# Order of the head in a two-layer field-product kernel: products ahead of the low part of h, weight splits first, low products one item later

## The edit

- GpSimd splits one tile of chunk 2's layer 0, item (0, 2, 0), where it split none.
- ScalarE rounds all four weight groups of layer 1 ahead of chunk 0, and its work of chunk 0 has an order of its own.
- GpSimd takes the low parts of all four weight groups ahead of the items.
- VectorE makes the second half of chunk 1's layer 0 products ahead of the low part of h, and the squares of chunk 2 one item earlier.
- TensorE runs the low products of item (1, 0, 1) between the first passes and the low products of item (0, 2, 0).

```diff
-L0_POOL_LOWS = [0, 0, 0, 1, 0, 1, 0, 1, 0, 1, 0, 1, 0, 1, 1, 0]
+L0_POOL_LOWS = [0, 0, 1, 1, 0, 1, 0, 1, 0, 1, 0, 1, 0, 1, 1, 0]
@@ ScalarE
             sums0(0, 0)
             sums0(0, 1)
-
-            for c in range(CHUNKS):
+            high_w1(2)
+            high_w1(3)
+
+            relu_h(1)
+            fetch_a(2)
+            high((1, 0, 1))
+            sums0(1, 0)
+            squares(2)
+            high((0, 2, 0))
+            square_highs(2)
+            high((1, 0, 2))
+            fetch_p(1, 0)
+            sums0(1, 1)
+            high((1, 0, 3))
+
+            for c in range(1, CHUNKS):
                 high((1, c, 0))
-                if c == 0:
-                    high_w1(2)
-                if c > 0:
-                    fetch_p(c, 1)
+                fetch_p(c, 1)
...
                 high((1, c, 1))
-                if c == 0:
-                    high_w1(3)
@@ GpSimd
+            for i in range(GROUPS):
+                low_w1(i)
             for item in ORDER:
-                if item[0:2] == (1, 0):
-                    low_w1(item[2])
@@ VectorE
             second_products(0)
+            second_products(1)
             low_h()
-            second_products(1)
...
-                if ORDER[n - 3][0] == 0 and ORDER[n - 3][1] > 1:
+                if before == (0, 2, 0):
+                    low_squares(2)
+                elif ORDER[n - 3][0] == 0 and ORDER[n - 3][1] > 2:
                     low_squares(ORDER[n - 3][1])
@@ TensorE
             for item in ORDER[2:]:
                 wait_bank(item)
                 floats(item, highs(item))
+                if item == (1, 0, 1):
+
+                    continue
+                if item == (0, 2, 0):
+                    lows((1, 0, 1))
                 lows(item)
```

More of the change, by code:

```diff
@@ L352, in _ @@
                     sums0(c + 1, 1)
-                if c > 0:
-                    relu1(c - 1)
+                relu1(c - 1)
                 if c + 2 < CHUNKS:
@@ L359, in _ @@
                     fetch_p(c + 1, 0)
-                if c + 2 > 1 and c + 2 < CHUNKS:
+                if c + 2 < CHUNKS:
                     squares(c + 2)
                 high((1, c, 3))
-                if c + 2 > 1 and c + 2 < CHUNKS:
+                if c + 2 < CHUNKS:
                     square_highs(c + 2)
```

## The program it belongs to

```python
def _cin_forward(inputs, Ws, bs):          # inputs (1024, 32, 64), W0 (128, 32*32), W1 (128, 64*32)
    x0 = inputs
    h = inputs
    finals = []
    for i in range(2):
        z = einsum('bhd,bmd->bhmd', h, x0).reshape(batch, H * M, dim)
        out = relu(einsum('bcd,oc->bod', z, Ws[i]) + bs[i][None, :, None])
        if i == 0:
            h = out[:, :64, :]
            finals.append(out[:, 64:, :])
        else:
            finals.append(out)
    return jnp.sum(jnp.concatenate(finals, axis=1), axis=-1)
```

## Baseline

| what | value |
|---|---|
| median time of 3 runs | 264.34 us |
| time of the profiled execution | 264.44 us |
| its span, slowest core (all cores 261.1 to 262.6) | 262.6 us |
| TensorE (PE) busy | 250.0 us, 95% |
| VectorE (DVE) busy | 230.3 us, 88% |
| ScalarE (ACT) busy | 235.0 us, 89% |
| GpSimd (POOL) busy | 234.5 us, 89% |
| mean granted TensorE clock | 0.998 to 1.000 |

### One profiled run, no edit

How to read it: one execution, slowest core, us unless ns; L and a number is a source line. 1 busy time by engine, 2 the same in 40 slices (tenths; PEclk the granted TensorE clock), 3 DMA queues, 4 the chain that set the end, 5 groups by cost and what they waited for, 6 DMA issues and landing times.

```text
span 262.6 us, 3076 instructions; the slowest of 8 cores (261.1 to 262.6 us)
## 1 busy us (share of the span) xinstructions
PE 250.0 (95%) x905; PEld 170.5 (65%) x905; DVE 230.3 (88%) x204; ACT 235.0 (89%) x486; POOL 234.5 (89%) x84
## 2 busy tenths in 40 slices
PE   1997889999999999999999999999999999999994
PEld 1443356675867767685867768586776758587772
DVE  1567988899999999999999999999999999988951
ACT  3685999999999999999999999999999999998921
POOL 1561999999999999998999899998999999899980
PEclk9999999999999999999999999999999999999999
DMA  6999329294662929476482828557381846043000
GB/s 140 310 266 275 84 62 219 92 208 142 135 226 65 223 88 200 149 153 203 107 224 70 228 98 183 176 126 235 77 234 61 190 162 147 13 99 71 0 0 10
DMA packets 12593, 37.76 MB, mean 144 GB/s; under 512 B 1440, under 2 KB 2016, under 8 KB 10784
## 3 DMA queue, kind: packets, MB, share of 16 engines
q1 hardware_dynamic: 12272, 37.20, 53.1%
q10 hardware_dynamic: 224, 0.23, 0.4%
q0 software_dynamic: 80, 0.13, 0.2%
HBM read 21.73 MB, written 0.10 MB: 83 GB/s over the span
## 4 chain that ended last, share of the span: by engine, by line
ACT 39%; issue 20%; PE 17%; POOL 12%; DVE 5%; DMA 4%; SPq 1%; ACTq 1%; DVEq 0%; POOLq 0%
ACT zh L286 11%; POOL zl L391 10%; ACT out L304 8%; ACT p_ps L316 7%; ACT zh L289 4%; PE out L596 4%; DMA w1f<-w 4%; PE out L583 3%; PE out L615 3%; PE out L582 3%; DVE sq L438 3%; ACT r L322 3%; ACT h L298 2%; DVE p_ps L460 2%; POOL w1l L381 2%
## 5 line engine op out<-in xcount | busy, mean ns | idle before, releaser
L391 POOL TENSOR_TENSOR zl<-z,zh 128x1536 fp32r<-128x1536 f32 (+2 forms) x70 | 223.7, 3247 | 10.7 <-ACT zh L286 10.2
L455 DVE TENSOR_TENSOR z<-p_ps,q_sb 128x1536 f32<-128x1536 f32 (+1 forms) x63 | 121.4, 1928 | 3.8 <-PE out L596 3.0
L286 ACT ACTIVATE zh<-z 128x1536 fp32r<-128x1536 f32 (+2 forms) x70 | 95.1, 1368 | 4.1 <-DVE z L455 3.9
L582 PE MATMUL out<-zh,w1h 128*128 128x512 f32 x185 | 73.2, 396 | 1.5 <-ACT zh L286 1.5
L583 PE MATMUL out<-zh,w1l 128*128 128x512 f32 x185 | 73.1, 395 | 0.0
L615 PE MATMUL out<-zl,w1h 128*128 128x512 f32 x185 | 61.4, 439 | 1.0 <-POOL zl L391 1.0
L615 PEld LDWEIGHTS out<-zl,w1h 128*128 128x128 f32 x185 | 34.7, 188 | 17.8 <-issue 8.9
L596 PE MATMUL out<-z,w0f 128*128 128x512 f32 x98 | 44.3, 592 | 0.0
L582 PEld LDWEIGHTS out<-zh,w1h 128*128 128x128 f32 x185 | 34.8, 188 | 11.3 <-issue 3.3
L583 PEld LDWEIGHTS out<-zh,w1l 128*128 128x128 f32 x185 | 34.8, 188 | 8.3
L304 ACT ACTIVATE out<-out,small_sb 64x64 f32<-64x64 f32 x128 | 35.1, 274 | 0.4
(11 more groups left out here) (59 smaller groups left out, 195.4 us busy)
## 6 DMA issues: line engine op xcount, KB each, us to landing
q_sb<-spread SPq DMA_DIRECT2D x14, 1280.0 KB, 9.6
p_sb<-h SPq DMA_DIRECT2D x60, 256.0 KB, 4.0
w1f<-w SPq DMA_DIRECT2D x4, 256.0 KB, 9.4
q_sb<-spread SPq DMA_DIRECT2D x1, 768.0 KB, 7.6
q_sb<-spread SPq DMA_DIRECT2D x1, 512.0 KB, 9.0
p_sb<-w SPq DMA_DIRECT2D x2, 128.0 KB, 5.6
p_sb<-w SPq DMA_DIRECT2D x1, 256.0 KB, 5.9
p_sb<-picks ACTq DMA_DIRECT2D x1, 160.0 KB, 3.0
```

What stands on the lines that cost most here:

```text
L286: nc.scalar.activation(zh[:, slot(item), some], z[:, slot(item), some], ACT.Copy).then_inc(zh_ready, 1)
L391: nc.gpsimd.tensor_tensor(zl[:, slot(item), some], z[:, slot(item), some], zh[:, slot(item), some].bitcast(F32), ALU.subtract).then_inc(zl ...
L455: nc.vector.tensor_tensor(z[:, slot(item), 0:n], p.unsqueeze(1).to_broadcast([P, n, N]), q[:, 0:n], ALU.mult).then_inc(z_ready, 1)
L582: nc.tensor.matmul(bank(item), wh[j], zh[:, slot(item), j], start=opens(item, j), stop=False)
```

## On the chip

About level: a run takes 0.43% less time than it did.

| | before | after |
|---|---|---|
| median of 7 runs each | 264.44 us | 263.41 us |
| ratio of the times | | 0.9957, 95% interval 0.9945 to 0.9969 |
| profiled execution, its time | 264.44 us | 264.0 us |
| its span, slowest core (all cores) | 262.6 us (261.1 to 262.6) | 262.2 us (260.1 to 262.2) |

The kernel is faster by 0.43%, about 1.1 us. Disturbed runs are left out of the ratios, so a ratio can differ a little from that of two medians.

A forecast was written before the change was run, and what follows sets the result against it. The prediction took GpSimd's queue as first gate and ScalarE's idle time as second: 1.26 us less some 0.3 leaves 0.95, below GpSimd's 1.3, so 264.34 - 0.95 = 263.4 us, range 262.5 to 264.3 us.

The forecast's parts named there:

- TensorE, freed of its waits, would next wait for GpSimd: Behind the head: TensorE gains more than GpSimd's 1.3 us at first, then waits for GpSimd's low parts.
- the cap that its sum went by: From the head to 68 us: ScalarE's idle time, 1.26 us less about 0.3 us, leaves 0.95 us of gain.
- Before the head's end 0.36 us of TensorE's wait comes off: Head: VectorE's second half products move ahead of the low part of h, removing TensorE's 0.36 us wait for them.
- It is swallowed at the landing of chunk 2's fields: Head: the 0.36 us is lost again, as ScalarE copies chunk 2's fields only when their transfer lands, 23.00 us.
- GpSimd gains 1.3 us, 2.6 off and 1.3 for the tile: Behind 25 us: two weight passes leave GpSimd's queue, 1.31 + 1.30 us; an added low part costs about 1.3 us.
- ScalarE is the second gate; it can come forward only by its idle time of 1.26 us, less 0.3: Until 68 us: ScalarE has 1.26 us idle, some 0.3 us spent waiting for VectorE; once full, the offset stays.
- 0.95 us: Whole kernel: the predicted gain, ScalarE's 1.26 us of idle time less some 0.3 us of waiting for VectorE.
- The loss that was feared by its order: ScalarE's added work delays third item's inputs past 1.26 us idle: 0.5 us later, 264.8 us; slower by over 0.2%: 0.08.
- The square product no longer costs 1.04 us: Square product at 34.07 us, behind the head: TensorE's wait of 1.04 us for it goes away.

## Looking back

### Why the prediction was right, and where it was not

The predicted 263.4 us is the measured time (263.41 us), and that TensorE, freed of its waits, would next wait for GpSimd was right. But three of its steps were wrong, and the cap that its sum went by was not the one that set most of the outcome.

**The main cause.** TensorE has no idle time in the long middle, so what counts is what it stands still for behind the head. Times here count from ScalarE's rounding of item (1, 0, 1), which ends the head, and are medians of the eight cores. The new order of the squares and low products brings TensorE 2.44 us earlier to item (1, 0, 2). GpSimd, which needs 3.46 us an item where TensorE needs 2.95, then makes it wait, and at item (1, 1, 1) 1.35 us are left. These are GpSimd's own advance of 0.83 us (low parts done at 20.69 instead of 21.52 us) and the slack of 0.52 us that TensorE had left it there. The squares of chunk 3, no earlier than before, take another 0.10 us. To the kernel's end it is 1.12 us. The full gain needs both parts: with the weight passes moved alone the kernel took 264.47 us against 264.48; with the new order alone it was faster by 0.16%, 0.4 us, and TensorE 0.52 us earlier at item (1, 1, 1), the bare slack; with the new order and the tile but without the weights moved it was slower by 0.17%, and TensorE 0.54 us later there, since GpSimd was 1.06 us later; with all, faster by 0.43%.

**"Before the head's end 0.36 us of TensorE's wait comes off": wrong.** The profile put TensorE's gap down to VectorE's products. In the changed kernel they are done 5 us ahead (at 14.6 us, on the core whose gap ends at 20.04 us), and the gap of 0.35 us is still there, without a releaser. With VectorE's order undone it is 0.36 us. It stands where TensorE goes from the products of h in the short format back to float32 ones; what makes it was not tried. The releaser was only the engine that had signalled last.

**"It is swallowed at the landing of chunk 2's fields": true of the core read, not of the kernel.** That row had 2.04 us of waiting for the transfer. On five of the eight cores before, ScalarE copied the fields 0.7 us after the start of chunk 1's relu, its own duration, without waiting; there 0.36 us could have counted, had they come off.

**"GpSimd gains 1.3 us, 2.6 off and 1.3 for the tile": right sign, wrong terms.** The first of the two weight passes stood in a hole: without it GpSimd waited 1.41 us for ScalarE's next rounding. The tile filled this hole, so it cost nothing: with the tile taken back the ratio to the kernel before was 0.9953, the whole change's 0.9957. What counts is the second weight pass, which took the 1.2 us between the low parts of items (1, 0, 2) and (1, 0, 3). GpSimd's advance was 0.83 us and not 1.3, mainly because a wait of 0.33 us for ScalarE's rounding of item (1, 0, 3) stands in the pass's place. Two errors of one size, a saving too large and a cost that was none, nearly cancelled.

**"ScalarE is the second gate; it can come forward only by its idle time of 1.26 us, less 0.3": wrong, and this was the term that made the sum.** Its idle time did go (1.95 us in gaps over 0.06 us in the 60 us behind the head before, 0.37 after), but as an effect. With 1.8 us of its work left out some 29 us behind the head the kernel took the same time, ratio 0.9950 to the kernel before, and ScalarE waited 0.98 us for TensorE. An engine busy for 14.79 of 15 us had looked like the limit. The limit was TensorE beside it with 15.00 of 15, and for the first 21 us behind the head GpSimd's pace. That 0.95 us came so near to 1.1 is chance. ScalarE did have a hand in two places nearer to the head. Its rounding of item (1, 0, 3) starts 0.75 us later than before (8.69 against 7.94 us), behind four sums, which is GpSimd's wait of 0.33 us; and its square high of chunk 3 starts at 23.37 against 23.30 us, which is TensorE's loss of 0.10 us. As a gate it so let 1.25 us pass, not 0.95. This is read from the rows; no run took work from ScalarE ahead of these places, so how much more a lighter ScalarE would give there stays open. The loss that was feared by its order did not come: the rounding for the third item, (1, 0, 2), starts at 4.87 us, before at 4.85 us.

**"The square product no longer costs 1.04 us": right,** and it was about half of what TensorE gained there, on the core shown before: the low products of item (1, 0, 1), for which TensorE had waited 0.99 us, no longer hold up layer 0 either.

**What took some back.** On three of eight cores ScalarE waits for the fields of chunk 4, which it did on none before. Core 2 of the changed kernel, timeline:

```profile
51.19 0.60 ACT L269 ACTIVATE a_ps<-q_sb 128x512 f32<-128x512 f32 x1 [0.78 <-DMA q_sb<-spread]
```

Cores 2 and 6 end 0.5 to 0.7 us later, counted from the head's end, than the other cores (238.74 and 238.55 against about 238.0 us). The issue of this transfer stands behind that of chunk 2's h, and ScalarE's relu for that comes 0.35 us later than before (12.63 against 12.28 us), while all that follows is earlier. That the one leads to the other is not shown: with the weight passes put back the relu came later still (13.06 us), again 14.79 us ahead of the copy, and no core waited.

The Trainium skill, Trainium Kernel Development and Optimization, section Performance Expectations, calls matmul busy time a bad metric for how close a kernel is to roofline, because matmuls are pipelined. The trace agrees in part: TensorE's rows give 0.24 us of idle time at an item where its starts show half a microsecond lost, while 15.00 busy of 15.00 did name the engine that sets the time.

### What to carry to other kernels

When an order is changed so that one engine comes earlier, list, item by item, when it starts and when each producer is done; the smallest of the slack that was there plus the producer's own advance is the most that is gained, and a faster consumer gives the rest back at once. Go through all producers: here GpSimd left 1.35 us and the squares 1.25 us. And compare starts that are recorded alike: the first product behind a change of format was recorded early unless it waited, so the second one was used here. A pass taken out of a full queue is worth nothing where it stood in front of an input that was not yet there, and a pass put there costs nothing. Before a nearly full engine is called the limit, look for one that is fuller, and before a releaser's wait is counted, look whether the same gap stands where that engine is long done.

### What the runs showed of the hardware

The time at which TensorE comes to its full rate is the main thing that sets the cores apart in the head. Two weight loads of the changed kernel's slowest core, and the stretches they lie in (the eighth column is the granted clock):

```profile
14.13 0.33 PEld L536 LDWEIGHTS out<-z,w0f 128*128 128x128 f32 x1 [0.52 <-issue]
14.90 0.19 PEld L542 LDWEIGHTS out<-p_sb,small_sb 128*128 128x128 f32 x1 [0.44 <-issue]
```

```profile
11.00:14.00 3.00, 3.00 (x4) 1.05 (x4) 2.76 (x2) 1.73 (x4) 2.44 (x2) 1.00 1.03 285
14.00:17.00 3.00, 3.00 (x7) 1.28 (x6) 0.60 (x1) 0.61 (x2) 2.14 (x2) 1.00 1.08 302
```

Up to 14.1 us loads take 0.33 us and products start 0.85 us apart, from 14.9 us on 0.19 and 0.43 us: 512 columns at 0.85 and 0.43 us are rates with the ratio of the two clock levels, 1.2 and 2.4 GHz, though the granted clock reads 1.00 in both stretches. TensorE had been at products since 5.8 us, with gaps, and without a gap from 8.85 us. On the core shown before the step came at 10.5 us, and the rounding of h, which follows these products, starts at 13.93 to 15.53 us on the cores before and 13.93 to 16.39 us after: a spread of 1.6 and 2.5 us, more than the gain. The rounding goes with the last slow load, at 9.8 and 13.93 us on one core before, 12.9 and 15.53 us on another, 14.1 and 16.39 us on the slowest core after. The Trainium skill, TensorE: Matmul & The Clock Gate, Part 1: The HAM clock gate, says that the array starts at half rate until activity releases it and that the number of slow matmuls varies from run to run of one kernel; by that the spread is no effect of the change, and the trace agrees, as some cores of either kernel have a late step and others an early one.

GpSimd's 128x1536 subtraction took 3.45 to 3.62 us in every kernel here (medians 3.51 to 3.52) and ran gapless for 15 us and more with starts 3.46 us apart, so its queue could be added up to 0.05 us.
